# Rounded two-pass matmuls for means, variances and denominators in a fused vision kernel, with VectorE's work reordered

### What is the reference?

```python
# attention; x is a layer norm of the tokens, 64 images of 144 tokens, D = 128, 8 heads
_x = _ln(x, ln0_w, ln0_b, -1)
q = exp(clip(_x @ qw + qb, -10, 10)); k = exp(clip(_x @ kw + kb, -10, 10)); v = x @ vw + vb
kv = cumsum(einsum('blah,bldh->bladh', k, v), axis=1)
qkv = einsum('blah,bladh->bldh', q, kv)
den = einsum('blah,blah->blh', q, cumsum(k, axis=1))
y = x[..., None] + _ln(qkv / den, ln1_w, ln1_b, (-2, -1))   # mean and variance over D and heads
h1 = relu(y.reshape(B, L, D * H) @ w1 + b1)
return relu(h1 @ w2 + b2) + x
# expert layer: 8 experts, all computed, the best two of each token weighted
logits = x @ router_w + router_b          # x is again a layer norm: mean, then mean square
for e in experts:
    gate, up = split(x @ Wgu[e] + bgu[e])
    acc += (((up + 1) * quick_gelu(gate)) @ Wd[e] + bd[e]) * w[e]
```

### Which lines change?

In attention the mean, the variance and the denominators are each computed as two rounded passes (low part, then high part). ScalarE makes the high part, GpSimd the low one. VectorE does the denominator products ahead of the centring, the mean moves from bank 4 to bank 0, and the places on TensorE of mean, variance and the MLP's last passes shift. In the expert layer centring and mean square are two rounded passes too, and the bias product is one pass over 24 rows (high and low parts stacked); their places move by one expert. The inputs gain a constant column and the bias stacked three times.

```diff
-                        over_heads(6 * c, s["z_out"], 8 * c + 6, 8 * c + 8, zs1).then_inc(s["zsum"], 1)
+                        over_heads(6 * c, s["z_out"], 8 * c + 6, 8 * c + 8, sum1).then_inc(s["zsum"], 1)
+                        pool.wait_ge(s["zs_hi"], c + 1)
                         at_least(pool, s["var"], c)
-                        over_heads(6 * c + 3, s["zz"], 2 * c + 1, 2 * c + 2, vs1).then_inc(s["vsum"], 1)
+                        low(sum_lo, sum1, sum_hi).then_inc(s["zs_lo"], 1)
+                    if a:
+                        pool.wait_ge(s["ks_hi"], n + 1)
+                        at_least(pool, s["den"], 2 * n)
+                        low(ks_lo, ksum, ks_hi).then_inc(s["ks_lo"], 1)
+                    if e:
+                        pool.wait_ge(s["zs_lo"], c + 1)
+                        over_heads(6 * c + 3, s["zz"], 2 * c + 1, 2 * c + 2, sum1).then_inc(s["vsum"], 1)
+                        pool.wait_ge(s["vs_hi"], c + 1)
+                        pool.wait_ge(s["mean"], c + 1)
+                        low(sum_lo, sum1, sum_hi).then_inc(s["vs_lo"], 1)
...
+                def both_parts(out, const, low, high):
+                    mm(out, const[:, :], low, start=True, stop=False)
+                    return mm(out, const[:, :], high, start=False, stop=True)
...
-                        mlp1(1, range(0, 2))
-                        pe.wait_ge(s["zsum"], c + 1)
-                        mm(bank[4][:, 0:PAIR], core.meanh, zs1[:, :], start=True, stop=True).then_inc(s["mean"], 1)
-                        mlp1(1, range(2, HEADS))
+                        mlp1(1, range(0, 6))
+                        pe.wait_ge(s["const_r"], CONSTS)
+                        pe.wait_ge(s["zs_lo"], c + 1)
+                        if a:
+                            pe.wait_ge(s["exp"], 4 * n + 1)
+                        else:
+                            at_least(pe, s["rz"], c)
+                        both_parts(bank[0][:, 0:PAIR], meanh_r, sum_lo[:, :], sum_hi[:, :]).then_inc(s["mean"], 1)
+                        mlp1(1, range(6, HEADS))
...
+                        mlp1(2)
                         pe.wait_ge(s["zc"], 2 * c + 2)
-                        mlp1(2)
-                    if a:
+                    if a:
+                        pe.wait_ge(s["const_r"], CONSTS)
+                        pe.wait_ge(s["ks_lo"], n + 1)
                         for half in range(2):
-                            pe.wait_ge(s["qc"], 2 * n + half + 1)
-                            mm(bank[half][:, 0:PAIR], core.blk, ksum[:, half * PAIR:(half + 1) * PAIR],
-                               start=True, stop=True).then_inc(s["den"], 1)
+                            nx = slice(half * PAIR, (half + 1) * PAIR)
+                            both_parts(bank[half][:, 0:PAIR], blk_r, ks_lo[:, nx], ks_hi[:, nx]).then_inc(s["den"], 1)
...
-                        pe.wait_ge(s["vsum"], c + 1)
-                        mm(bank[1][:, 0:PAIR], core.meanh, vs1[:, :], start=True, stop=True).then_inc(s["var"], 1)
-                        mlp1(3, range(4, HEADS)).then_inc(s["m"], 1)
+                        mlp1(3, range(4, 6))
+                        pe.wait_ge(s["vs_lo"], c + 1)
+                        both_parts(bank[1][:, 0:PAIR], meanh_r, sum_lo[:, :], sum_hi[:, :]).then_inc(s["var"], 1)
+                        mlp1(3, range(6, HEADS)).then_inc(s["m"], 1)
...
                         head_inputs(1 - par, 0)
+                        head_inputs(1 - par, 1)
+                        if e:
+                            pe.wait_ge(s["lnz"], c + 1)
+                        head_inputs(1 - par, 2)
                     if e:
                         pe.wait_ge(s["xs_lo"], c + 1)
                         for f in range(4):
                             mlp1_end(f)
                     if b:
-                        for i in range(1, 6):
-                            if e and i >= 3:
+                        for i in range(3, 6):
+                            if e:
                                 pe.wait_ge(s["hid"], 4 * c + i - 2)
                             head_inputs(1 - par, i)
...
+                        act.wait_ge(s["zsum"], c + 1)
+                        at_least(act, s["var"], c)
+                        nc.scalar.copy(sum_hi[:, :], sum1[:, :]).then_inc(s["zs_hi"], 1)
+                    if a:
                         act.wait_ge(s["kclip"], n + 1)
                         at_least(act, s["kk_in"], COPIES * n)
                         nc.scalar.copy(k_hi[:, :], qk[:, 2 * PAIR:4 * PAIR]).then_inc(s["k_hi"], 1)
+                        act.wait_ge(s["qc"], 2 * n + 2)
+                        at_least(act, s["den"], 2 * n)
+                        nc.scalar.copy(ks_hi[:, :], ksum[:, :]).then_inc(s["ks_hi"], 1)
...
+                        act.wait_ge(s["vsum"], c + 1)
+                        act.wait_ge(s["mean"], c + 1)
+                        nc.scalar.copy(sum_hi[:, :], sum1[:, :]).then_inc(s["vs_hi"], 1)
...
-                    if e:
-                        dve.wait_ge(s["mean"], c + 1)
-                        for i in range(2):
-                            x = z[:, :].rearrange("p (a b c n) -> p b a c n", a=2, b=2, c=2)[:, i]
-                            for half in range(2):
-                                y = x[:, half]
-                                last = tt(y, y, over(bank[4][:, 0:PAIR], 2), ALU.subtract)
-                            last.then_inc(s["zc"], 1)
...
                             tt(ksum[:, nx], q[:, nx], ksum[:, nx], ALU.mult).then_inc(s["qc"], 1)
+                    if e:
+                        dve.wait_ge(s["mean"], c + 1)
+                        for i in range(2):
+                            x = z[:, :].rearrange("p (a b c n) -> p b a c n", a=2, b=2, c=2)[:, i]
+                            for half in range(2):
+                                y = x[:, half]
+                                last = tt(y, y, over(bank[0][:, 0:PAIR], 2), ALU.subtract)
+                            last.then_inc(s["zc"], 1)
...
+                    pool.wait_ge(s["h_hi"], j + 1)
+                    at_least(pool, s["ch"], j)
+                    nc.gpsimd.tensor_tensor(h_lo[:, :], hT[:, bass.ds(j * CHUNK, CHUNK)], h_hi[:, :].bitcast(F32), ALU.subtract
+                                            ).then_inc(s["h_lo"], 1)
+                    pool.wait_ge(s["sq_hi"], j + 1)
+                    at_least(pool, s["ssq"], j)
+                    nc.gpsimd.tensor_tensor(sq_lo[:, :], square[:, :], sq_hi[:, :].bitcast(F32), ALU.subtract
+                                            ).then_inc(s["sq_lo"], 1)
...
-                    mm(bank[7][:, 0:CHUNK], down_b[:, :], tokwT[:, :], start=True, stop=False)
+                    mm(bank[7][:, 0:CHUNK], bias3[:, :], w3T[:, :], start=True, stop=False)
...
-                    if a:
-                        at_least(pe, s["xn"], j)
-                        mm(bank[6][:, 0:CHUNK], core.center, hT[:, bass.ds(j * CHUNK, CHUNK)],
-                           start=True, stop=True).then_inc(s["ch"], 1)
                     if b:
                         pe.wait_ge(s["x_lo"], i + 1)
                         up(i, bpar, 0)
                     if a:
-                        pe.wait_ge(s["sq"], j + 1)
+                        pe.wait_ge(s["const_r"], 2)
+                        pe.wait_ge(s["h_lo"], j + 1)
+                        at_least(pe, s["xn"], j)
+                        mm(bank[6][:, 0:CHUNK], ones_c[:, :], h_lo[:, :], start=True, stop=False)
+                        mm(bank[6][:, 0:CHUNK], ones_c[:, :], h_hi[:, :], start=False, stop=True).then_inc(s["ch"], 1)
+                    if b:
+                        up(i, bpar, 1)
+                        down(i, 0)
+                    if a:
+                        pe.wait_ge(s["sq_lo"], j + 1)
                         at_least(pe, s["tokwT"], j - 1)
                         at_least(pe, s["gap"], j)
-                        mm(bank[7][:, 0:CHUNK], core.mean, square[:, :], start=True, stop=True).then_inc(s["ssq"], 1)
-                    if b:
-                        up(i, bpar, 1)
-                        down(i, 0)
+                        mm(bank[7][:, 0:CHUNK], ones_m[:, :], sq_lo[:, :], start=True, stop=False)
+                        mm(bank[7][:, 0:CHUNK], ones_m[:, :], sq_hi[:, :], start=False, stop=True).then_inc(s["ssq"], 1)
+                    if b:
+                        up(i, bpar, 2)
+                        down(i, 1)
                     if c:
                         if a:
                             pe.wait_ge(s["lnv"], j + 1)
+                        else:
+                            pe.wait_ge(s["b3"], 1)
                         finish(m)
                     if b:
-                        for e in range(2, 4):
-                            up(i, bpar, e)
-                            down(i, e - 1)
+                        up(i, bpar, 3)
+                        down(i, 2)
...
-                        act.wait_ge(s["ch"], j + 1)
```

(93 more changed lines are left out.)

8 lines of the change are left out of this document (2 added, 6 removed).

### What did one profiled run look like?

How to read it: one execution, slowest core, us unless ns; L and a number is a source line. 1 busy time by engine, 2 the same in 40 slices (tenths; PEclk the granted TensorE clock), 3 DMA queues, 4 the chain that set the end, 5 groups by cost and what they waited for, 6 DMA issues and landing times. The chain is left out here.

```text
span 3084.2 us, 53151 instructions
## 1 busy us (share of the span) xinstructions
PE 2733.7 (89%) x15668; PEld 2330.4 (76%) x15668; DVE 2196.5 (71%) x6912; ACT 1857.6 (60%) x3970; POOL 712.1 (23%) x936
## 2 busy tenths in 40 slices
PE   8789999999999998999999999988886767676766
PEld 6578888888888887899999999956654555555555
DVE  4366676676676673666666666684669999999997
ACT  1255655555555553444444444376577998999986
POOL 0033443443443343000000000003202232322221
PEclk9899999999999999999999999998997888888878
DMA  8423322322322321100000000000000000000000
GB/s 325 129 70 75 77 63 73 77 65 71 77 66 69 77 69 31 64 1 0 0 0 0 0 0 0 0 1 0 0 0 1 4 9 6 8 6 8 6 9 14
DMA packets 100367, 119.54 MB, mean 39 GB/s; under 512 B 18521, under 2 KB 93537, under 8 KB 100002
## 3 DMA queue, kind: packets, MB, share of 16 engines
q1 hardware_dynamic: 99826, 117.36, 13.8%
q10 hardware_dynamic: 432, 0.99, 0.1%
HBM read 38.06 MB, written 4.72 MB: 14 GB/s over the span
## 5 line engine op out<-in xcount | busy, mean ns | idle before, releaser
L1035 ACT ACTIVATE moe_gel<-banks,moe_up_b 128x384 f32<-128x384 f32 x384 | 220.7, 581 | 362.2 <-PE banks L953 361.9
L1093 DVE SCALAR_TENSOR_TENSOR moe_hid<-banks,moe_up_b,moe_gel 128x384 f32<-128x384 f32 x384 | 234.9, 617 | 208.2 <-ACT moe_gel L1035 207.6
L560 PE MATMUL banks<-att_u_hi,att_m_lo 128*128 128x288 f32 x1024 | 331.5, 324 | 2.7 <-DVE att_z L827 1.3
L561 PE MATMUL banks<-att_u_hi,att_m_hi 128*128 128x288 f32 x1024 | 302.0, 295 | 0.0
L562 PE MATMUL banks<-att_u_lo,att_m_hi 128*128 128x288 f32 x1024 | 301.1, 294 | 0.0
L963 PE MATMUL banks<-moe_w_down,moe_hid 128*128 128x128 f32 x2304 | 290.2, 276 | 1.2
L963 PEld LDWEIGHTS banks<-moe_w_down,moe_hid 128*128 128x128 f32 x2304 | 282.4, 191 | 5.7 <-issue 5.0
L951 PE MATMUL banks<-moe_x_hi,moe_w_lo 128*128 128x384 f32 x768 | 281.6, 367 | 0.6 <-DVE moe_hid L1093 0.6
L953 PE MATMUL banks<-moe_x_hi,moe_w_hi 128*128 128x384 f32 x768 | 258.6, 337 | 0.0
L952 PE MATMUL banks<-moe_x_lo,moe_w_hi 128*128 128x384 f32 x768 | 258.6, 337 | 0.0
L509 POOL TENSOR_TENSOR att_zs<-att_z 128x576 f32<-128x576 f32 x128 | 201.5, 1597 | 191.4 <-ACT att_z L725 126.6
(11 more groups left out here) (345 smaller groups left out, 7333.8 us busy)
## 6 DMA issues: line engine op xcount, KB each, us to landing
x<-in_x SPq DMA_DIRECT2D x32, 858.0 KB, 4.6
att_kk<-att_k_hi SPq DMA_DIRECT2D x256, 72.0 KB, 2.1
att_kk<-att_k_lo SPq DMA_DIRECT2D x256, 72.0 KB, 2.1
att_qq<-att_q_hi SPq DMA_DIRECT2D x256, 72.0 KB, 2.1
att_qq<-att_q_lo SPq DMA_DIRECT2D x256, 72.0 KB, 2.1
out_tokens<-pat_final SPq DMA_DIRECT2D x24, 192.0 KB, 2.0
fold_w<-in_att_w SPq DMA_DIRECT2D x1, 2048.0 KB, 17.9
moe_w_up<-in_moe_up SPq DMA_DIRECT2D x8, 256.0 KB, 6.6
```

The source lines that it names most:

```text
L560: mm(out, w["m_lo"][:, m], u_hi[:, of_head(h)], start=h == 0, stop=False)
L561: mm(out, w["m_hi"][:, m], u_hi[:, of_head(h)], start=False, stop=False)
L1035: f(gel[c][:, :], bank[2 * c][:, 0:CHUNK], ACT.Gelu_apprx_sigmoid, bias=up_b[:, 4 * e + c:4 * e + c + 1]).then_inc(s["gelu"], 1)
L1093: v.scalar_tensor_tensor(out=hid[e % 2][:, c * CHUNK:(c + 1) * CHUNK], in0=bank[2 * c + 1][:, 0:CHUNK], scalar=up_b1[:, m:m + 1], in1=gel[ ...
```

### What were the times without the change?

| what | value |
|---|---|
| time, median of 3 (lowest to highest) | 3084.78 us (3084.18 to 3084.93) |
| profiled execution, its own time and its span | 3086.09 us, 3084.2 us |
| busy: PE, PEld, DVE, ACT, POOL | 2733.7, 2330.4, 2196.5, 1857.6, 712.1 us |
| granted TensorE clock, mean | 0.94 |
| attention, 300 to 1200 us; one pair | about 33.3 us |
| expert layer, to about 2000 us; one chunk | about 32.0 us |
| L836, the two denominator products on DVE, 128x288 | 1630 ns each |
| L827, centring on DVE, 128x576 | 737 ns each, four a pair |
| L636, denominator matmul; L621, mean; L652, variance | 2 instructions of 406, 456, 406 ns each matmul |
| L743, a rounding copy 128x288 on ACT | 432 ns |
| L509, `att_vs`, a sum 128x288 on POOL | 806 ns |

### What was predicted before the run?

TensorE was taken to bound both changed stages. From 3084.8 us, 28 us off in the expert layer and 2 us off in attention gave 3055 us, range 3026 to 3074, with faster by over 0.2% at 0.88.

### Did it help?

Slower: a run takes 0.66% more time than it did.

The change made the kernel slower. Four runs had a median of 3104.0 us (3099.65 to 3114.86) against 3084.48 us before; the ratio is 1.0066, with a 95% interval of 1.0053 to 1.008. The forecast was 3055 us.

The account below looks back on a forecast made before the run.

Parts of the forecast that it names:

- the sum for attention: Attention: shorter matmuls save 1.06 us of TensorE time a pair, a wait of about 1.1 eats it; 2 us gained in all.
- the wait before the variance: Attention: variance matmul can start near 730.4 while TensorE reaches it near 729.3, a wait of about 1.1 us a pair.
- The subtraction: Attention, behind the variance's last sum: a GpSimd subtraction of 0.80 us, after a rounding copy of 0.43.
- VectorE's order: Attention: centring after the denominator products ends the last sum about 1.2 us later; products shrink from 1.6 to about 0.5 each.
- The expert layer: Expert layer: rounded passes save 1.3 us a chunk, 31 us over 24 chunks, net 28 us.
- the centring: Expert layer, one of two statistics matmuls: two rounded passes, 0.35 us in place of about 0.72.
- exposed splitting: Expert layer, first chunk: about 3 us of splitting is exposed; later splits hide in an expert's 3.4 us of TensorE work.
- The strongest way to slower: Attention: longer variance chain and GpSimd slowing VectorE's copies hold TensorE 1.5 us more in 32 pairs, 48 us; slower 0.07.

### Why was the prediction wrong?

The forecast was a gain of about 30 us, 28 in the expert layer and 2 in attention; the kernel lost 19.5 us in one session and 28.4 in the other. The main cause is the rounded variance in attention: with the variance alone put back to one plain float matmul the changed kernel took 3067.97 us in place of 3114.45 on the same chip, 46.5 us less, and was faster than the kernel before (3086.04). The second is a branch of the pattern layer that changed rounding set off once. In the trace it lengthens one window by 25 us; without the branch the changed kernel took 3088.84 us, 15.2 and 25.6 us less than its two medians with it, neither of them measured beside that run.

**The step that failed is the sum for attention.** The prediction said that the variance comes at the end of a chain, that a rounding copy and a GpSimd subtraction behind the sum make TensorE wait 1.1 us a pair, and that this eats the 1.06 us that shorter matmuls give: 34 us of waits against 33 saved over 31 pairs. The mechanism is there, and the wait before the variance was nearly of the forecast size: 0.72 or 1.78 us, mostly in turn, 40.2 us in all or 1.3 a pair. So of the 46.5 us that the rounded variance costs, some 26 had been charged (34 of waits less 8 of matmul time). But the 31 pairs took 26.6 us more. TensorE was idle for 46 us more than before (59.7 against 13.7), and its busy time fell by 19.4 us (1006.1 to 986.7), not by 33. These terms were missing or mis-sized, beside the wait that was 6 us too short:

- Waits before the mean, 4.4 us in the 31 pairs, had no term.
- A wait costs more than its length. After one of 0.72 us the next two matmuls start 1.01 and 0.24 us on, where 0.13 is normal: 0.27 us beyond the idle time. For 46 waits that would be up to 12 us, by estimate.
- After some of the waits of 1.78 us the granted clock falls: 0.54 over the 2 us behind one, with matmuls 0.24 us apart in place of 0.13, and that pair takes 35.8 us in place of 34.2. In all 20.5 us of the 31 pairs ran at the lower level, and none before, which costs at most half of it, 10 us. The Trainium skill, "TensorE: Matmul & The Clock Gate", section "What's actually happening", says that the clock is set by how busy the array has been of late; the trace agrees so far as, between the filling and the draining of the pipeline of pairs, the level falls only behind these stalls. The prediction had no term for it.
- The subtraction was taken at 0.80 us, the duration of a sum of that size with VectorE elsewhere. Here it runs beside VectorE's subtraction for the keys and its product for the queries, which read two operands from SBUF each. It took 1.40 us where VectorE's product began at the same time (711.27) and kept its own 0.75; in the next pair GpSimd began ahead of that product, took 1.01, and the product took 1.34. The Trainium skill states in "SBUF — State Buffer", section "Who interferes with whom", that a VectorE instruction with two SBUF inputs contends with a GpSimd instruction that reads SBUF, and that the order of issue decides which one is held up. The trace agrees: of two that overlap, the one that began later is the stretched one, and where both began at once it was GpSimd's. What this contention costs in waiting is not settled: in the kernel without the branch ten variances had a subtraction of only 0.85 us, and TensorE waited 0.72 us all the same.

The comparison with plain variance splits in the same way. The 31 pairs differ by 47.7 us (1048.3 against 1000.6): 38.7 us more idle time (60.4 against 21.7) and 9.0 us more busy time (987.9 against 978.9). The latter fits an estimate of 10 us for 39 more waits at 0.27, at most 8 for 17 us more at the lower level (23.8 against 6.8), and 8 less for the one matmul made cheaper. What the price hid is a real gain: with the variance plain, the rounded mean and denominators and VectorE's new order bring a pair from 33.2 us to 32.4 or 32.7, 9 to 19 us in all.

**VectorE's order was judged rightly.** The two denominator products shrank from 1630 ns each to 455, with no GpSimd work beside them any more, and centring behind them did no harm: with plain variance no variance matmul waited but the very last.

**The expert layer was near.** It was forecast at 1.3 us a chunk, and gave 1.03: 23 chunks went from 728.0 to 704.4 us. The term that failed most is the centring, forecast at 0.37 us saved. Its two passes take less time, but TensorE then waits for VectorE's product, 0.27 us, so nearly nothing is left. For the first chunk 3 us of exposed splitting were forecast; the stretch up to its end grew by 3.3 us in the whole change, and by 1.6 with the expert layer's part alone.

**The untouched layers had no term at all.** The prediction took them as constant. But the change alters rounding, and the pattern layer's quick selection has an exact branch for tiles that it does not settle. The expert layer's part alone sends one tile there (a window of 56.8 us against about 31), attention's part alone none. The branch's 25 us are more than the expert layer's 23 chunks gain (23.6): by itself that part took 3090.7 us against 3086.28.

The strongest way to slower that the prediction named, for about 3105 us and with a chance of 0.07, is not what happened, though the number fits the first session's 3104. It had the variance's chain hold TensorE for 2.6 us in each of 32 pairs; the wait was 1.3. The number is met by luck, as the lost clock, the time behind each wait and the unforeseen branch make up for it.

### What carries over to other kernels?

Trading TensorE time for a split on two other engines paid here where the input is ready early (the means and denominators) and lost at the end of a chain that TensorE meets with little to spare. Count the hand-overs, the contention of the subtraction with whatever VectorE does then, the time lost behind a wait and the clock, and not the wait's length alone. Where a later stage takes a data-dependent branch, a change in rounding is a change in its work: look for tiles or lines that one trace has and the other has not before explaining time by timing. Judge a mixed change by its parts, since here a loss of 46 us from the rounded variance went in together with parts that gain 18 us without it.

### What did the runs show of the hardware?

- Behind a stall of 1.78 us in an otherwise full TensorE (busy 2.94 us of the 4.70 that end with it) the granted clock fell to 0.54 over the next 2 us. Not every stall of that length did it: of the 15 of 1.6 to 1.8 us in the 31 pairs four were followed by the lower level. Pairs with such a stall took 34.2 us, or 35.8 when it happened.
- The branch costs 5.54 us before the first instruction of VectorE in its body and 3.10 us between the last one and what follows it, beside 16.4 us from the start of the first copy to the end of the last product. The 8.6 us are not bare branching: in them VectorE's sequencer steps through nine flags, about 0.9 to 1.4 us each, of which the load of the flag is 0.3.
- The new kernel's times spread more than the old one's. Runs of the change without the branch went from 3072.57 to 3094.04 us, of the kernel before beside them from 3082.36 to 3089.07. In its profiled execution most variances waited 0.72 us, in that of the whole change about every other one waited 1.78. The waits of 1.78 go with a subtraction of 1.4 us that starts together with VectorE's product, those of 0.72 with one of 0.85 or 1.0 us that starts ahead of it. But the subtraction explains only 0.4 of the 1.06 us between the two waits; the rest is that the sum ends 0.7 us earlier, measured against TensorE being ready for it, in the pairs with the short wait. What sets that was not tested.
